# Audio tower layer on eight cores: early products in fp32r halves, a new order of loads and first pairs, integer weights cast by GpSimd, silu in the last batch

## The diff under test

- The readout product, the bias row and the one-hot bias table product are split into fp32r halves. The constant scalings of the query weights go to the bias table and to the bias addition.
- The one-hot table is issued first on SyncE's queue, the small table is stored from SyncE, and loads are put in a new order; the bias of pair 0 comes ahead of the first V weights.
- The first layer norm, its transposes and pair 0's queries and keys are split by token tile or by operand, with an order of their own among the fp32 token products; pairs 0 and 1 have orders of their own on TensorE, ScalarE and VectorE.
- Low halves of the integer weights are gone. GpSimd casts these weights a second time to plain fp32, which only the branch for large integers reads; the flag comes from sums of squares of the high halves. GpSimd also takes low halves (and two high halves) of some attention weights from VectorE and ScalarE. The first gate and up products of batch 0 move behind the branch.
- The last batch's gate is one silu of ScalarE and one product of VectorE, in place of a tanh and two operations of VectorE.

```diff
+        whole = {w: sb(f"{w}_whole", [P, *shapes[w]], F32) for w in ("wg", "wu", "wd")}
...
+            emb_split = [sb(f"emb_{half}", [BUCKETS, H], F32R, early) for half in ("hi", "lo")]
             b_row = sb("b_row", [1, D], F32, early)
+            b_split = [sb(f"b_{half}", [1, D], F32R, early) for half in ("hi", "lo")]
+            r_in_split = [sb(f"rt_{half}", [P, KD, B], F32R, early) for half in ("hi", "lo")]
             rt = sb("rt", [P, KD, B], F32, early)
             emb_sb = sb("emb_sb", [BUCKETS, H], F32, early)
-            ones_row = sb("ones_row", [1, P], F32, early)
...
+        hot_r = pT[0:BUCKETS, 0, 0].rearrange("p k q -> p (k q)")
+        w2_hi, w2_lo = (qk[:, 1, half].rearrange("p (k n) -> p k n", k=KD) for half in range(2))
...
-        WARM_UP = 16
+        WARM_UP = 11
...
+        HI_AT = {2: (12, 10), 3: (11, 13), 4: (14,), 5: (15,)}
+        LO_AT = {2: (10,), 3: (11,)}
+        POOL_LO_AT = {1: (6,), 2: (12,), 4: (13,), 6: (14,), 7: (15,)}
+        INT_HI_AT = {3: (16, 17), 5: (18, 19), 6: (20,), 7: (21,)}
+        INT_WHOLE_AT = {8: (16,), 9: (17, 18), 10: (19,), 14: (20,), 15: (21,)}
+        SQUARES_AT = {6: (16,), 7: (17, 18), 8: (19,), 9: (20,), 10: (21,)}
...
-                sp.dma_start(w2[:], tok_w[D:2 * D, :].rearrange("(k p) n -> p k n", p=P)).then_inc(r_in, 16)
+                sp.dma_start(hot_sb[:], one_hot).then_inc(hot_in, 16)
                 sp.dma_start(w1[:], tok_w[0:D, :].rearrange("(k p) n -> p k n", p=P)).then_inc(w1_in, 16)
-                for batch in range(B):
-                    load_x(batch)
-                for j in range(3):
-                    load_weights(j)
+                sp.dma_start(w2[:], tok_w[D:2 * D, :].rearrange("(k p) n -> p k n", p=P)).then_inc(w2_in, 16)
+                load_x(0)
+                load_weights(0)
+                sp.wait_ge(rel_out, 1)
+                sp.dma_start(rel_dram[:, 0:REL], rel_sb).then_inc(rel_stored, 16)
+                load_x(1)
+                load_weights(1)
+                load_x(2)
+                load_x(3)
                 sp.wait_ge(rel_stored, 16)
                 load_bias(0)
+                load_weights(2)
+                load_bias(1)
+                load_weights(4)
                 load_weights(3)
-                load_weights(4)
-                load_bias(1)
-                load_weights(5)
                 load_weights(6)
                 load_bias(2)
+                load_weights(5)
                 load_bias(3)
                 load_weights(7)
...
+                pool.memset(prob[:, :, :, :, S:T], 0.0).then_inc(consts, 1)
+                pool.memset(hot_r[:, REL:2 * T].bitcast(F32), 0.0).then_inc(consts, 1)
...
+                def readout_split():
+                    pool.wait_ge(r_in, 32)
+                    pool.tensor_copy(r_in_split[0][:], rt[:]).then_inc(r_split, 1)
+                    pool.tensor_copy(b_split[0][:], b_row[:]).then_inc(r_split, 1)
+                    pool.wait_ge(r_split, 2)
+                    pool.tensor_tensor(r_in_split[1][:], rt[:], r_in_split[0][:].bitcast(F32), ALU.subtract
+                                       ).then_inc(r_split, 1)
+                    pool.tensor_tensor(b_split[1][:], b_row[:], b_split[0][:].bitcast(F32), ALU.subtract
+                                       ).then_inc(r_split, 1)
...
+                def own_piece(n, done):
+                    loaded, hi, lo, j, _ = pieces[n]
+                    pool.wait_ge(piece_in[j], 16)
+                    pool.tensor_copy(hi, loaded).then_inc(pool_hi, 1)
+                    pool.wait_ge(pool_hi, done)
+                    pool.tensor_tensor(lo, loaded, hi.bitcast(F32), ALU.subtract).then_inc(load_lo[j], 1)
                 def piece_low(n):
-                    loaded, hi, lo, _, _, _ = pieces[n]
-                    pool.wait_ge(piece_hi, n + 1)
-                    pool.tensor_tensor(lo, loaded, hi.bitcast(F32), ALU.subtract).then_inc(wo_piece_lo, 1)
+                    loaded, hi, lo, j, nth = pieces[n]
...
+                def first_layer_rstd():
+                    for t in range(TT):
+                        pool.wait_ge(first_eps, t + 1)
+                        pool.tensor_tensor(rstd[:, 0, t:t + 1], var_eps[:, 0, t:t + 1], minus_half[:, t:t + 1],
...
                     for t in range(TT):
-                        ins = pool.tensor_scalar(normed[:, t, :], src[:, t, :], mean_var[:, n, t, 0:1],
-                                                 rstd[:, n, t:t + 1], ALU.subtract, ALU.mult)
+                        ins = pool.tensor_scalar(normed[:, t, :], src[:, t, :], minus_mean[:, n, t:t + 1],
+                                                 rstd[:, n, t:t + 1], ALU.add, ALU.mult)
                     ins.then_inc(ln_done[n], 1)
...
+                def integer_whole(n):
+                    loaded, _, full, _, _ = pieces[n]
+                    pool.tensor_copy(full, loaded).then_inc(int_whole, 1)
...
+                first_layer_rstd()
+                piece_low(1)
+                piece_low(5)
                 def step(G, i, g, prev, nxt):
                     if g == 4 and prev:
                         normalise(1, i - 1)
...
+                    if G == 1:
+                        own_piece(8, 1)
+                        own_piece(9, 2)
                     for n in POOL_LO_AT.get(G, ()):
                         piece_low(n)
                     for n in INT_HI_AT.get(G, ()):
                         integer_high(n)
+                    for n in INT_WHOLE_AT.get(G, ()):
+                        integer_whole(n)
...
+                def as_stored(half, whole_products):
+                    return half.bitcast(F32) if whole_products else half
                 def readouts():
-                    for k in range(KD):
-                        pe.matmul(ps[0:B, bank_t[0], 0:D], rt[:, k, :], w2[:, k, :], start=(k == 0), stop=False)
-                    pe.matmul(ps[0:B, bank_t[0], 0:D], ones_row[:, 0:B], b_row[:], start=False, stop=True
-                              ).then_inc(r_mm, 1)
+                    pe.wait_ge(r_split, 4)
+                    pe.wait_ge(w2_split_lo, 1)
+                    split_mm(ps[0:B, bank_t[0], 0:D], lambda a, k: r_in_split[a][:, k, :],
+                             lambda b, k: (w2_hi, w2_lo)[b][:, k, :], range(KD), stop=False)
+                    for half in range(2):
+                        mm = pe.matmul(ps[0:B, bank_t[0], 0:D], warm[0:1, 0:B], b_split[half][:],
+                                       start=False, stop=(half == 1))
+                    mm.then_inc(r_mm, 1)
+                def bias_rows():
+                    pe.wait_ge(consts, 9)
+                    pe.wait_ge(rel_split, 3)
+                    for half in range(2):
+                        mm = pe.matmul(ps[0:H, bank_s[0], :], emb_split[half][:], hot_r,
+                                       start=(half == 0), stop=(half == 1))
+                    mm.then_inc(rel_mm, 1)
...
+                def first_norm_transposed(t):
+                    pe.wait_ge(first_normed, t + 1)
+                    for k in range(KD):
+                        mm = pe.transpose(ps[:, bank_t[1 - t], k * P:(k + 1) * P],
+                                          normed[:, t, k * P:(k + 1) * P], ident[:])
+                    mm.then_inc(first_T_mm, 1)
...
+                def first_queries_keys():
+                    pe.wait_ge(first_T_hi, TT)
+                    for j, ready in enumerate((first_q_mm, qk_mm)):
+                        c = j * INNER
+                        pe.wait_ge(act_hi[(Q_FIRST, K_FIRST)[j]], 2)
+                        for n, (a, b) in enumerate(LHS_HI_ONLY + ((1, 0),)):
+                            if n == 1 and j == 0:
+                                pe.wait_ge(first_T_lo, TT)
+                            if n == 2:
+                                pe.wait_ge(load_lo[(Q_FIRST, K_FIRST)[j]], 2)
+                            mm = split_mm(ps[:, first_qk_bank[j], j * T:(j + 1) * T],
+                                          lambda a, k: wqk[a][:, k, c:c + P], lambda b, k: xnT[:, b, k, :],
+                                          range(KD), start=(n == 0), stop=(n == 2), parts=[(a, b)])
+                        mm.then_inc(ready, 1)
...
-                                      parts=PARTS if has_lo else LHS_HI_ONLY)
+                                      lambda a, k: w[has_lo][:, k, m * P:(m + 1) * P],
+                                      lambda b, k: as_stored(hnT[:, b, k, :], has_lo), range(KD),
+                                      parts=LHS_HI_ONLY)
...
                             pe.wait_ge(v_lo, count(4, i, 1))
                             values(i, 2)
-                        if g == 4 and prev:
+                        if g == 4 and prev and G != BRANCH_AT - 1:
                             gate_up(i - 1, 0, has_lo)
                         if g == 5 and prev and i < B - 1:
...
                         score_banks_free()
                         scores(i, g)
```

(184 more changed lines are left out.)

219 lines of the change are left out of this document (121 added, 98 removed).

## What the kernel has to compute

```python
# x: (32, 256, 256); token 0 is the readout
def tok(X, W, b):
    readout, other = X[:, :1, :], X[:, 1:, :]
    W1, W2 = W[:256], W[256:]
    proj = einsum('bpd,de->bpe', other, W1) + einsum('bod,de->boe', readout, W2) + b
    return gelu(proj)                                  # (32, 255, 256)
def attn(x, emb_weight, qkv_w, o_w):                   # 16 heads of 64
    q, k, v = heads of x @ qkv_w.T                     # qkv_w (3072, 256)
    bias = emb_weight[rel_buckets(S)]                  # 32 buckets of relative position
    scores = einsum('bhqd,bhkd->bhqk', q, k) * 64 ** -0.5 + bias
    a = einsum('bhqk,bhkd->bhqd', softmax(scores), v)
    return a.reshape(B, S, 1024) @ o_w.T
def ffn(x, w_gate, w_up, w_down):                      # int32 in -127..127, times 1 / 127
    h = silu(x @ wg.T) * (x @ wu.T)                    # 768 wide
    return h @ wd.T
h = tok(x, W, b)
h = h + attn(layernorm(h), ...)
h = h + ffn(layernorm(h), ...)
```

## Baseline

| | before |
|---|---|
| time, median of 3 runs | 267.2 us (265.59 to 276.46) |
| time of the profiled execution | 268.35 us |
| its span, slowest core | 266.5 us |
| TensorE (PE) busy | 241.6 us, 91% |
| VectorE (DVE) busy | 210.9 us, 79% |
| ScalarE (ACT) busy | 181.7 us, 68% |
| GpSimd (POOL) busy | 152.1 us, 57% |
| granted clock of TensorE, mean over the cores | 0.96 to 0.99 of full |

### Its profile

The page is one execution under the profiler, slowest core; times in us unless marked ns, Lnnn a source line. Parts: engine busy times, 40 slices in busy tenths (PEclk is TensorE's granted clock), DMA queues, the critical chain, the costliest instruction groups (busy, mean ns, idle before and its releaser), DMA issues.

```text
span 266.5 us, 6159 instructions; the slowest of 8 cores (260.7 to 266.5 us)
## 1 busy us (share of the span) xinstructions
PE 241.6 (91%) x2248; PEld 220.5 (83%) x2248; DVE 210.9 (79%) x638; ACT 181.7 (68%) x502; POOL 152.1 (57%) x194
## 2 busy tenths in 40 slices
PE   7397696997879979999999999999999999988894
PEld 5195585997778879899999998999999999877793
DVE  0234459889889999988978899989778999887773
ACT  2117478778777887678877677788776678686351
POOL 4110030898848746997575469966654595663432
PEclk9669689899999999999999999999999999999999
DMA  5949999000000000000000010000000100000011
GB/s 127 304 101 298 311 277 272 25 0 2 0 4 0 1 4 2 0 2 1 2 0 2 1 42 1 2 2 0 2 0 4 42 2 0 2 0 4 0 42 42
DMA packets 8937, 12.83 MB, mean 48 GB/s; under 512 B 925, under 2 KB 6346, under 8 KB 8906
## 3 DMA queue, kind: packets, MB, share of 16 engines
q1 hardware_dynamic: 8474, 12.30, 15.8%
q10 hardware_dynamic: 432, 0.12, 0.3%
HBM read 11.34 MB, written 1.08 MB: 47 GB/s over the span
## 4 chain that ended last, share of the span: by engine, by line
PE 57%; DVE 21%; ACT 9%; issue 7%; DMA 3%; POOL 1%; ACTq 1%; DVEq 0%
PE ps L493 34%; PE ps L585 7%; PE ps L614 7%; DVE prob L1225 5%; ACT prob L947 4%; PE ps L602 4%; DVE pT L1233 3%; DMA hot_sb<-one_hot 3%; DVE qk L1201 2%; PE ps L518 2%; DVE heads L1261 2%; ACT qk L933 1%; DVE v L1209 1%; DVE stats L1130 1%; PE ps L542 1%
## 5 line engine op out<-in xcount | busy, mean ns | idle before, releaser
L424 POOL TENSOR_TENSOR prob<-prob,inv 128x510 f32<-128x510 f32 x63 | 64.3, 1039 | 59.7 <-DVE inv L1239 59.4
L947 ACT ACTIVATE prob<-prob,neg_top 128x255 f32<-128x255 f32 x128 | 63.5, 501 | 9.7 <-DVE neg_top L1225 9.7
L954 ACT ACTIVATE pT<-ps 128x512 fp32r<-128x512 f32 x64 | 34.8, 596 | 33.3 <-PE ps L602 33.3
L493 PE MATMUL ps<-xnT,wqk_hi 128*128 128x256 f32 x256 | 48.4, 288 | 3.1 <-DVE wqk_lo L1114 2.7
L1225 DVE CUSTOM_DVE_ANT_0 prob<-ps,bias 128x255 f32<-128x255 f32 x128 | 47.3, 420 | 4.7 <-PE ps L585 3.8
L614 PE MATMUL ps<-pT,v 128*128 128x256 f32 x248 | 38.5, 292 | 9.2 <-DVE pT L1233 8.7
L493 PEld LDWEIGHTS ps<-xnT,wqk_hi 128*128 128x128 f32 x256 | 39.8, 190 | 5.5 <-issue 3.0
L614 PEld LDWEIGHTS ps<-pT,v 128*128 128x128 f32 x248 | 33.0, 191 | 12.2 <-DVE pT L1233 10.6
L1233 DVE TENSOR_TENSOR pT<-ps,pT 128x512 fp32r<-128x512 f32 x64 | 41.6, 684 | 0.4 <-ACT pT L954 0.3
L493 PE MATMUL ps<-xnT,wqk_lo 128*128 128x256 f32 x128 | 35.9, 281 | 0.0
L585 PE MATMUL ps<-qk 64*128 64x256 f32 x384 | 32.7, 305 | 1.5 <-DVE qk L1201 1.5
(11 more groups left out here) (139 smaller groups left out, 477.8 us busy)
## 6 DMA issues: line engine op xcount, KB each, us to landing
bias<-bias_rows SPq DMA_DIRECT2D x8, 384.0 KB, 13.3
wqk_raw<-w_qk SPq DMA_DIRECT2D x4, 512.0 KB, 8.9
xt<-x_cols SPq DMA_DIRECT2D x4, 256.0 KB, 9.0
wv_raw<-w_v SPq DMA_DIRECT2D x2, 512.0 KB, 12.1
wo_raw<-w_o SPq DMA_DIRECT2D x1, 1024.0 KB, 15.6
wg_raw<-w_gate SPq DMA_DIRECT2D x1, 768.0 KB, 14.6
wu_raw<-w_up SPq DMA_DIRECT2D x1, 768.0 KB, 15.2
wd_raw<-w_down SPq DMA_DIRECT2D x1, 768.0 KB, 16.7
```

The lines of the kernel that those rows point to most:

```text
L424: pool.tensor_tensor(pr, pr, by, ALU.mult).then_inc(prob_done, 1)
L493: mm = pe.matmul(dst, lhs(a, k), rhs(b, k), start=(start and n == 0), stop=(stop and n == last), skip_group_check=skip)
L947: ex = act.activation(pr, pr, ACT.Exp, bias=neg_top[:, g % 2, hh, t:t + 1], scale=-1.0, accum_out=total[:, g % 2, hh, t:t + 1])
L954: act.activation(transposed(0, half), transposed_in(half), ACT.Copy).then_inc(pT_hi, 1)
```

## Timing with the edit

The edit saved 3.9% of the run time.

The changed kernel takes 257.18 us (median of 4 runs, 256.3 to 258.56), the kernel before 267.72 us beside it. The ratio is 0.9611, interval 0.953 to 0.9692: faster by 3.9%. The forecast was 258.5 us in 253 to 265. Medians are over all executions; in some executions, whatever the kernel, the cores of a die run slower at a lower clock, and the ratios leave these out.

A forecast was written before the change was run, and what follows sets the result against it. The early stretch was taken as latency-bound, with VectorE near its limit from 60 to 100 us. 267.2 - 4 - 2.5 - 1 - 2 + 1 - 0.3 = 258.4 us; predicted 258.5 us, range 253 to 265.

The forecast's parts named there:

- First tokens 4 us sooner: Start of the kernel: one-hot table issued first, first tokens no longer behind fp32 readout products, starting near 10 us, not 14.
- Queries and keys overtaking tokens, 2.5 us with the load order: Pair 0: first queries and keys pass one fp32 token tile and batch 3, less data queued ahead; scores near 24 us.
- Pair 1's queries and keys ahead of the values, 1 us: Early pairs on TensorE: putting pair 1's queries and keys ahead of the values saves perhaps 1 us more.
- Pairs 2 to 4 should not lose the gain to late weights.: Early loads: the DMA share of 0.35 from 15 to 20 us should fill, so weights come in time; no separate size.
- VectorE relief, 2 us: 60 to 100 us, VectorE near its limit: 5.6 us of low halves of integer weights go, counted as 2 us gained.
- GpSimd gives 1 us back: 60 to 100 us: GpSimd takes over work and may delay the normalised probabilities, costing 1 us.
- Silu, 0.3 us: Last batch: one VectorE operation less per tile where TensorE runs through, saving 0.3 us.
- The clock: Risk at the start: lower clock after early gaps eats the gain; with GpSimd holding the first 14 pairs, 269 us.

## Review

### Why the prediction was right, and which terms were not

The time fell where it was forecast, nearly all of it ahead of pair 4, and the sum of 258.4 us came within 1.2 us. That it came so close is in part luck. The terms add up to 8.8 us; the median core gained 13.3 us in the traces, and the time only 10.5, as in each of its four executions one core or more was late (the slowest at 254.5 to 256.7 us, the fastest at 249.5 to 249.9). Places in time are given below as the start of a pair's scores: the 32 steps of attention are pairs 0 to 31.

**Main cause.** The time fell from 267.7 to 257.2 us mainly because the first pairs come sooner, through the early reordering as a whole. On the median core 10.3 of the 13.3 us lie ahead of pair 4, whose scores start at 47.6 us where they started at 57.9. Putting the old load order, the old place of the fp32 token products and the old order of pair 0's step back together, and nothing else, moves that start to 55.3 us and the time to 261.25 us, 4.1 of the 10.5 us. Moving only the one-hot table to the front, in the kernel before, moves it from 57.9 to 55.5 us and gives 264.85 us, against 266.5 us beside it. The second cause is VectorE: with its six low halves of integer weights put back, the nine pairs from 4 to 13 take 61.0 us in place of 57.2. That kernel took 258.86 us, which alone is not clear of the noise; the stretch is 57.1 to 57.2 us on every core without them and 60.4 to 61.0 with them.

These kernels form a chain. Pair 4 starts at 57.9 us in the kernel before, 55.5 with the table first, 55.3 with everything but the three orders, and 47.6 in the changed kernel. So the table's place brings 2.4 us there, the three orders 7.7, and all the rest (the split first layer norm, the fp32r form, the later orders) 0.2 as long as the three orders are missing. In the time the ratios along this chain are 0.9949, 0.9763 and 0.9611, or about 1.4, 5.0 and 4.1 us. The middle step holds VectorE's relief and the silu. The traces place about 3.4 of its 5.0 us; no run assigns the rest, which the intervals of the ratios could also make up.

**First tokens 4 us sooner.** They start at 8.56 us on the core where they started at 13.85, 5.3 us sooner; the forecast was near 10. The cause was credited too simply. With the table first in the kernel before, TensorE met the low halves of the tokens instead (2.3 us), and first scores came 1.9 us sooner on the median core. With the readout and table products back in plain fp32 the first scores came 0.6 us later, pair 4's 1.3 us later, and the time was 256.11 us: their number format brought nothing in the time.

**Queries and keys overtaking tokens, 2.5 us with the load order.** Pair 0's queries and keys were to pass three tiles of fp32 token products. First scores were forecast near 24 us and came at 21.5. Overtaking alone is worth 0.9 us there and the load order 2.7. The step had the wrong mechanism in one part: the three tiles still run ahead of pair 0's scores, so they are not saved. They only fill the 1.0 us in which TensorE otherwise waits for the low halves of pair 0's queries and keys. With either order undone alone the kernel takes 257.4 and 257.1 us. As single terms they should have been near zero; only as a group do they carry 4 us. Undone one by one, these two and the order of pair 0's step delay pair 4 by 1.5, 3.1 and 0.2 us, together by 7.7: the terms do not add up.

**Pair 1's queries and keys ahead of the values, 1 us.** Wrong as a single term: with the values put ahead again pair 4 comes 0.2 us later and the kernel takes 256.27 us, no longer than the changed kernel.

**"Pairs 2 to 4 should not lose the gain to late weights."** This step failed on some cores of the changed kernel. Five of the eight cores end at 249.9 to 250.5 us, the slowest at 254.5, and that one sets the time. Waits of ScalarE on it, 20 to 50 us:

```profile
ACT wv_hi L995 <- DMA wv_raw<-w_v: 3.1, 1, 3.1
```

The second half of the V weights, now queued behind the output weights and a bias, lands there at 37.34 us, VectorE's work behind it is late, and TensorE waits 2.0 us twice. On a fast core (end at 250.3 us) the same ScalarE copy starts at 34.20 us without a wait. The slow core did not issue it later (21.97 us, against 22.41): the transfer itself took 15.4 us there and at most 11.8 on the fast one, and why is not shown. The slowest core's timeline of TensorE, with idle time and what ended it in brackets:

```profile
39.66 0.74 PE L715 MATMUL ps<-pT,v 128*128 128x256 f32 x4 [1.99 <-DVE heads L1411]
42.35 1.23 PE L715 MATMUL ps<-pT,v 128*128 128x256 f32 x4 [1.96 <-DVE pT L1381]
```

The granted clock is 0.58 and 0.74 from 40 to 50 us after those gaps, so TensorE falls to 1.2 GHz for part of them, and pair 4 starts at 52.1 us, not 47.4. All of the 4.2 us between the slowest and the fast core's end arise here (pair 4 differs by 4.7). That the new place of this load matters is seen in other runs. With the old load order no core waits for V weights. In the four other edits of the changed kernel that keep the new one, ScalarE waits for them on the slowest core every time, 2.6, 1.0, 1.0 and 2.0 us. What a late core costs is seen with only the token products put back ahead: in three executions the slowest core ended at 255.5 to 255.7 us and the kernel took 257.3 to 257.6; in the fourth no core was late (251.3 to 252.3) and it took 254.15. A reading, not tested: the transfers run with full share until about 45 us before and after, so an earlier start reaches the point where their order decides.

**VectorE relief, 2 us.** Mis-sized: from pair 4 to 13 the median core gained 2.7 us net, and putting the low halves back into the changed kernel cost 3.8 us. Their own time there is 7.5 us, so the cost is half of it. In the trace with them put back they collide with GpSimd: a GpSimd cast of 128x768 takes 1.55 us beside one of them and 0.82 us alone. The Trainium skill, SBUF — State Buffer, Who interferes with whom, says that a VectorE instruction with two SBUF inputs contends with a GpSimd instruction that reads SBUF; this case's trace agrees, 0.82 us alone against 1.55 beside the low half.

**GpSimd gives 1 us back.** Borne out in size, in part. With VectorE's low halves back the stretch takes 61.0 us, 1.1 more than the 59.9 of the kernel before, which has the same low halves. So what else changed there, GpSimd's new work among it, costs 1.1 us in their company, and 3.8 less 1.1 is the net 2.7 us (forecast: 2 less 1). With the low halves gone, whether the casts still cost something was not tested. GpSimd's busy time rose only from 152.1 to 155.5 us, since its 12 normalisations of 128x256 fell from 1.23 to 0.55 us each and its low halves of the output weights from 1.65 to 1.28 us. From pair 13 to 31 every kernel here takes 116.2 us.

**Silu, 0.3 us.** From pair 31's scores to the end 29.6 us became 29.2. No kernel undid it alone, so this is read from the traces only.

**The clock.** The mean granted clock of the cores rose from 0.96-0.99 to 0.99-1.00, which was named only as a risk. Part of the spread between cores before goes with it: core 0 waited 4.3 us for the table and core 2 1.4 us, and they ended at 266.5 and 260.7 us, 5.8 apart, 5.6 of it already there at pair 4. Over all eight cores the four latest at pair 4 (58.6 to 60.4 us) had waited 2.4 to 5.3 us and the other four 1.1 to 3.4. TensorE's wait for the table on core 0 and on core 2 of the kernel before, and below it the same stretch on each:

```profile
PE ps L865 <- DMA hot_sb<-one_hot: 4.3, 1, 4.3
```

```profile
PE ps L865 <- DMA hot_sb<-one_hot: 1.4, 1, 1.4
```

```profile
10.00:20.00 10.00, 9.19 (x34) 6.99 (x34) 3.12 (x10) 0.77 (x2) 1.46 (x3) 0.57 0.59 161
```

```profile
10.00:20.00 10.00, 9.96 (x55) 9.02 (x54) 4.81 (x13) 3.60 (x9) 0.71 (x1) 0.87 0.77 240
```

TensorE is busy nearly all the time on both, and does 34 products on one and 55 on the other. The Trainium skill, TensorE: Matmul & The Clock Gate, Part 1, says that an idle array drops to 1.2 GHz and that work releases it; the trace agrees, 0.57 after the longer wait. Taking this wait away alone did not keep the clock up: with the table first in the kernel before, core 0 still had 0.66 from 10 to 20 us after a wait of 2.3 us for the low halves of the tokens.

### What to carry to other kernels

Where a start-up chain has several waits side by side, judge reorderings as a group: each alone may show nothing, and together they may be the gain. When time is set by the slowest core, read the milestone on every core, since a gain of 3 us on the median core can be absent from the slowest one, where a late transfer decides. Where VectorE is nearly full (17.6 of the 20 us from 60 to 80 us in the kernel before), one-off work such as splits of weights can cost half its own length, and it is longer still where it collides with GpSimd (1.81 us in place of 1.05 for one split here).

### What was not expected of the hardware

GpSimd's normalisation, a `tensor_scalar` over 128x256 with two per-row operands, takes 1.23 us as subtract and multiply and 0.55 us as add and multiply with the negated mean. All 12 of each agree (kernel before, then changed kernel):

```profile
L414 POOL TENSOR_SCALAR normed<-xt,mean_var,rstd x12: 1223/1228/1238, 60.2 to 215.3; 128x256 f32<-128x256 f32 x12
```

```profile
L461 POOL TENSOR_SCALAR normed<-xt,minus_mean,rstd x12: 552/554/560, 51.7 to 203.5; 128x256 f32<-128x256 f32 x12
```

Whether it is the operation or the layout of the mean (a step of two elements before, contiguous after) was not separated.

The issue of a transfer can hold SyncE long while the transfers run at full share: in the changed kernel one bias load took 5.52 us to issue on the slowest core and 9.01 us on a fast one, others 0.4 us. So the place of a load in that queue also sets when later ones are issued.
